# Layer 0's cross-attention queries: one f32 product against three float32r products of high and low parts

**Profile.** The page is one execution under the profiler, slowest core; times in us unless marked ns, Lnnn a source line. Parts: engine busy times, 40 slices in busy tenths (PEclk is TensorE's granted clock), DMA queues, the critical chain, the costliest instruction groups (busy, mean ns, idle before and its releaser), DMA issues. The chain is left out here.

```text
span 3113.6 us, 56242 instructions
## 1 busy us (share of the span) xinstructions
PE 2929.6 (94%) x20598; PEld 2068.3 (66%) x20598; DVE 2234.7 (72%) x4843; ACT 1805.5 (58%) x3254; POOL 1323.8 (43%) x1923
## 2 busy tenths in 40 slices
PE   5899999999999999799999898999999999999998
PEld 3566666666666666566666565676766666676776
DVE  4788888888888876333111296589999999999886
ACT  5788888888888874211111143555565566556553
POOL 4567677777677763100000163133334333433332
PEclk7999999999999999899999998999999999999999
DMA  7777777777777774533333354654434444453330
GB/s 156 150 117 117 110 119 116 111 116 114 118 115 120 108 104 111 202 108 116 127 102 110 112 183 128 144 98 85 84 69 79 84 78 74 76 92 65 61 51 18
DMA packets 303523, 330.85 MB, mean 106 GB/s; under 512 B 36534, under 2 KB 280102, under 8 KB 303248
## 3 DMA queue, kind: packets, MB, share of 16 engines
q1 hardware_dynamic: 288848, 303.19, 52.2%
q0 software_dynamic: 6144, 15.68, 1.5%
q10 hardware_dynamic: 8256, 8.39, 0.8%
HBM read 110.60 MB, written 65.08 MB: 56 GB/s over the span
## 5 line engine op out<-in xcount | busy, mean ns | idle before, releaser
L654 DVE TENSOR_REDUCE xa_mx<-bank 128x2 f32<-128x512 f32 x1024 | 668.3, 687 | 127.8 <-PE bank L644 124.9
L733 ACT ACTIVATE xa_p<-bank 128x512 f32<-128x512 f32 x1024 | 567.9, 597 | 207.2 <-PE bank L723 203.2
L1084 ACT ACTIVATE xa_p<-bank 128x384 f32<-128x384 f32 x512 | 235.3, 497 | 79.7 <-PE bank L1072 77.1
L2195 POOL DMA_INDIRECT sa_y<-expert_out,sa_s x64 | 68.3, 1067 | 499.0 <-DMA expert_out<-ex_y 481.3
L752 PE MATMUL bank<-xa_p,xa_v 128*32 128x256 f32 x4096 | 267.2, 384 | 0.3 <-DVE xa_p L742 0.3
L579 POOL TENSOR_TENSOR xa_pk<-ex_w,xa_pk 128x512 bf16<-128x512 f32 x32 | 37.0, 1157 | 529.8 <-ACT xa_pk L565 529.8
L1971 ACT ACTIVATE ex_h<-bank,ex_b 128x512 f32<-128x512 f32 x64 | 44.0, 687 | 362.3 <-PE bank L1960 362.3
L742 DVE TENSOR_SCALAR xa_p<-xa_p 128x1024 f32<-128x1024 f32 x256 | 181.7, 710 | 74.8 <-ACT xa_p L733 73.4
L1093 POOL TENSOR_SCALAR_AFFINE_SELECT xa_p<-xa_p 128x256 f32<-128x256 f32 x512 | 198.5, 409 | 65.2 <-ACT xa_p L1084 64.6
L1990 PE MATMUL bank<-ex_w,ex_h 128*128 128x256 f32 x1024 | 224.8, 380 | 1.2 <-issue 0.9
L1960 PE MATMUL bank<-ex_xt,ex_w 128*128 128x512 f32 x512 | 223.9, 595 | 0.7 <-ACT ex_xt L1951 0.7
(11 more groups left out here) (306 smaller groups left out, 6605.5 us busy)
## 6 DMA issues: line engine op xcount, KB each, us to landing
ex_w<-ra_parts SPq DMA_DIRECT2D x384, 128.0 KB, 4.4
xa_ks<-xa_pk SPq DMA_DIRECT2D x384, 128.0 KB, 4.6
ex_w<-in_L_ffn_W SPq DMA_DIRECT2D x32, 1024.0 KB, 7.1
xa_qs<-xa_pq SPq DMA_DIRECT2D x192, 128.0 KB, 4.6
ex_w<-xa_pq SPq DMA_DIRECT2D x192, 128.0 KB, 4.4
ra_x<-in_x SPq DMA_DIRECT2D x32, 256.0 KB, 7.3
xa_ctx<-in_ctx_t SPq DMA_DIRECT2D x64, 128.0 KB, 2.1
queue<-zeros ACTq DMA_DIRECT2D x4, 2048.0 KB, 11.3
```

The source lines that it names most:

```text
L654: c.nc.vector.tensor_reduce(c.xa.row_max[:, :, n], halves(c.banks[2 + n % 2]), AX.X, ALU.max).then_inc(s.max_taken, 1)
L733: c.nc.scalar.activation(c.xa.p_beside[:, n // 2 % 4, :, n % 2, :], halves(c.banks[n % 2]), ACT.Exp, scale=SCALE).then_inc(s.exp, 1)
L1084: c.nc.scalar.activation(c.xa.p_after[:, n // 2 % 4, n % 2, 0:S + P], c.banks[n % 2][:, 0:S + P], ACT.Exp, scale=1.0 / math.sqrt(2.0 * DH) ...
```

**Old kernel.**

| | before |
|---|---|
| time, median of 3 (us) | 3117.89 (3117.68 to 3119.97) |
| the profiled execution's own time (us) | 3115.8 |
| its span (us) | 3113.6 |
| PE busy | 2929.6 us (94%) |
| PE weight loads busy | 2068.3 us (66%) |
| DVE busy | 2234.7 us (72%) |
| ACT busy | 1805.5 us (58%) |
| POOL busy | 1323.8 us (43%) |
| mean granted TensorE clock | 0.985 |
| PE, DVE, ACT busy from 400 to 500 us | 94.77, 83.34, 86.17 us of 100 |

**Computes.**

```python
def _layernorm(x, axis=-1, eps=1e-05):
    m = jnp.mean(x, axis=axis, keepdims=True)
    v = jnp.var(x, axis=axis, keepdims=True)
    return (x - m) / jnp.sqrt(v + eps)

def _L0_xattn_ref(query, key_value, Wq, bq, Wk, bk, Wv, bv, Wo, bo):
    ...
    q = (query @ Wq + bq).reshape(B, Nq, H, D).transpose(0, 2, 1, 3)
    k = (key_value @ Wk + bk).reshape(B, Nkv, H, D).transpose(0, 2, 1, 3)
    v = (key_value @ Wv + bv).reshape(B, Nkv, H, D).transpose(0, 2, 1, 3)
    attn = jnp.einsum('bhqd,bhkd->bhqk', q, k) * scale
    attn = jnp.clip(attn, -CLAMP, CLAMP)
    attn = jax.nn.softmax(attn, axis=-1)
    ...
    x = jnp.einsum('bhqk,bhkd->bqhd', attn, v).reshape(B, Nq, Cq)
    return x @ Wo + bo
```

**Modification.** The normalised tokens and Wq are each held as two float32r tiles: the high part is a copy rounded to float32r, the low part is what remains of the f32 value. The query product becomes the sum of three products (high by high, low weights by high tokens, high weights by low tokens), accumulated in the same bank. Per sequence that is 12 matmuls of 128x128 by 128x256 in place of 4 in f32. ACT writes the high part of the tokens where it copied them before, and a new step of DVE, at slot 1440, subtracts it from the bank to make the low part. PE waits for that step before the queries. Wq is split once at the start. Slots of the other steps are as they were.

```diff
@@ -6,6 +6,7 @@
 import concourse.mybir as mybir
 
 F32 = mybir.dt.float32
+F32R = mybir.dt.float32r
 BF16 = mybir.dt.bfloat16
 F16 = mybir.dt.float16
 I32 = mybir.dt.int32
@@ -226,6 +227,10 @@
 
     c.dve.wait_ge(*c.consts.made)
     c.dve.wait_ge(c.loaded, 16 * c.loads)
+    c.dve.wait_ge(c.wx.split_high, 1)
+    c.step(c.dve_made, nc.vector.tensor_tensor(c.wx.Wq_low[:, :, :], c.wx.Wq_raw[:, :, :], c.wx.Wq_high.bitcast(F32)[:, :, :],
+                                               ALU.subtract))
+    c.wx.split_made = c.all_of(c.dve_made)
     for k in range(KC):
         c.step(c.dve_made, nc.vector.tensor_scalar(c.wx.bv_wide[:, k, :], c.consts.ones[:, :], c.wx.bv[:, k:k + 1], None, ALU.mult))
     c.wx.widened = c.all_of(c.dve_made)
@@ -246,6 +251,7 @@
     s = x.s = Box()
 
     s.ln, s.pow, s.xn_turned, s.xn_t = (c.sem("xa_" + n) for n in ("ln", "pow", "xnT", "xnt"))
+    s.xn_low = c.sem("xa_xn_low")
     s.ctx_in = c.pair("xa_ctx_in")
     s.q_made, s.k_made, s.v_made = (c.sem("xa_" + n) for n in ("qproj", "kproj", "vproj"))
     s.v = c.sem("xa_v")
@@ -270,7 +276,11 @@
 def cross_tiles(c, layer):
 
     x = c.xa
-    x.xn, x.xn_t = c.sb(f"xa{layer}_xn", [P, TC, D]), c.sb(f"xa{layer}_xnt", [P, KC, S])
+    x.xn = c.sb(f"xa{layer}_xn", [P, TC, D])
+    if layer:
+        x.xn_t = c.sb("xa1_xnt", [P, KC, S])
+    else:
+        x.xn_high, x.xn_low = c.sb("xa0_xnh", [P, KC, S], F32R), c.sb("xa0_xnl", [P, KC, S], F32R)
     x.stats, x.mv = c.sb(f"xa{layer}_stats", [P, TC, 6]), c.sb(f"xa{layer}_mv", [P, TC, 2])
     x.var, x.rstd = c.sb(f"xa{layer}_var", [P, TC]), c.sb(f"xa{layer}_rstd", [P, TC])
     x.rest_q, x.parts_q = c.sb(f"xa{layer}_rq", [P, KC, S]), c.sb(f"xa{layer}_pq", [P, 3, KC, S], BF16)
@@ -342,7 +352,20 @@
     c.pe.wait_ge(s.ln, 4 * b + 4)
     c.pe.wait_ge(*c.bank_out[bank])
     turn(c, bank, c.xa.xn, [P, P]).then_inc(s.xn_turned, 1)
-    c.bank_out[bank] = (s.xn_t, b + 1)
+    c.bank_out[bank] = (s.xn_low, b + 1) if b < B else (s.xn_t, b + 1)
+
+
+def act_xa_xn_high(c, bank, b):
+    s = c.xa.s
+    c.act.wait_ge(s.xn_turned, b + 1)
+    c.act.wait_ge(s.q_made, b)
+    c.nc.scalar.activation(c.xa.xn_high[:, :, :], halves(c.banks[bank]), ACT.Copy).then_inc(s.xn_t, 1)
+
+
+def dve_xa_xn_low(c, bank, b):
+    s = c.xa.s
+    c.dve.wait_ge(s.xn_t, b + 1)
+    c.nc.vector.tensor_tensor(c.xa.xn_low[:, :, :], halves(c.banks[bank]), c.xa.xn_high.bitcast(F32)[:, :, :], ALU.subtract).then_inc(s.xn_low, 1)
 
 
 def act_xa_xn_t(c, bank, b):
@@ -406,6 +429,26 @@
     c.pe.wait_ge(*c.bank_out[bank])
     token_matmuls(c, bank, c.xa.ctx[b % 2], c.wy.Wv).then_inc(s.v_made, 1)
     c.bank_out[bank] = (s.v_copied, b - B + 1)
+
+
+def split_matmuls(c, bank, left, right):
+
+    ps = c.banks[bank]
+    for m in range(KC):
+        for n, (a, b) in enumerate(((0, 0), (1, 0), (0, 1))):
+            for k in range(KC):
+                last = c.nc.tensor.matmul(ps[:, m * S:(m + 1) * S], left[a][:, k, m * P:(m + 1) * P], right[b][:, k, :],
+                                          start=(n + k == 0), stop=(n + k == 3))
+    return last
+
+
+def pe_xa_split_queries(c, bank, b):
+    s = c.xa.s
+    c.pe.wait_ge(s.xn_low, b + 1)
+    c.pe.wait_ge(*c.wx.split_made)
+    c.pe.wait_ge(*c.bank_out[bank])
+    split_matmuls(c, bank, (c.wx.Wq_high, c.wx.Wq_low), (c.xa.xn_high, c.xa.xn_low)).then_inc(s.q_made, 1)
+    c.bank_out[bank] = (s.rest_q, b + 1)
 
 
 def pe_xa_queries(c, bank, w, b):
@@ -874,7 +917,10 @@
     c.xa.keeps = [c.ra.sine[:, n].rearrange("p a c s -> p a (c s)") for n in range(2)]
     begin_loads(c, "layer0_in")
     w.Wv, w.Wo = load_weights(c, "wa_v", d["L0_attn_v_w_t"], D), load_weights(c, "wa_o", d["L0_attn_out_w_t"], D)
-    x.Wq, x.Wk, x.Wv, x.Wo = (load_weights(c, "wx0_" + n, d["L0_xattn_" + n], D) for n in ("Wq", "Wk", "Wv", "Wo"))
+    x.Wk, x.Wv, x.Wo = (load_weights(c, "wx0_" + n, d["L0_xattn_" + n], D) for n in ("Wk", "Wv", "Wo"))
+    x.Wq_high, x.Wq_low, x.Wq_raw = c.sb("wx0_Wqh", [P, KC, D], F32R), c.sb("wx0_Wql", [P, KC, D], F32R), c.xa.rest_q
+    x.split_high = c.sem("wx0_split", 1)
+    load(c, x.Wq_raw[:, :, :], d["L0_xattn_Wq"].rearrange("(k p) n -> p k n", p=P))
     y.Wv = w.Wv
     x.bq, x.bk, x.bv = (load_small(c, "bx0_" + n, [P, KC], d["L0_xattn_b" + n]) for n in "qkv")
     x.bo, x.bias = load_small(c, "bx0_o", [P, D], d["L0_xattn_bo"].partition_broadcast(P)), c.sb("bx0_all", [P, D])
@@ -1467,7 +1513,7 @@
         for b, _ in due(n, period, (2040,)):
             pe_xa_turn(c, 6, b)
         for b, _ in due(n, period, (2120,)):
-            pe_xa_queries(c, 6, c.wx, b)
+            pe_xa_split_queries(c, 6, b)
         for b, _ in due(n, period, (2296,)):
             pe_xa_values(c, 6, c.wx, b)
         for b, k in due(n, period, (2616, 2632, 2648, 2656, 2672, 2688, 2704, 2728, 2744, 2768, 2784, 2800, 2824, 2840, 2864, 2880)):
@@ -1519,6 +1565,8 @@
             dve_xa_stats(c, c.ra.x1[b % 4], c.ra.s.added, b + 1, b)
         for b, _ in due(n, period, (1368,)):
             dve_xa_normed(c, c.ra.x1[b % 4], b)
+        for b, _ in due(n, period, (1440,)):
+            dve_xa_xn_low(c, 6, b)
         for b, _ in due(n, period, (1512,)):
             dve_xa_rest_q(c, 6, c.wx, b)
         for b, k in due(n, period, (1704, 1712, 1728, 1736, 1744, 1752, 1760, 1768, 1776, 1784, 1808, 1816, 1824, 1832, 1848, 1856)):
@@ -1571,7 +1619,7 @@
         for b, _ in due(n, period, (1240,)):
             act_xa_middle_k(c, b)
         for b, _ in due(n, period, (1344,)):
-            act_xa_xn_t(c, 6, b)
+            act_xa_xn_high(c, 6, b)
         for b, _ in due(n, period, (1400,)):
             act_xa_high_q(c, 6, c.wx, b)
         for b, _ in due(n, period, (1432,)):
@@ -1670,6 +1718,8 @@
     act_ra_xn_t(c, 0)
     dve_ra_index(c, 0)
     act_ra_sines(c, 0)
+    c.act.wait_ge(c.loaded, 16 * c.loads)
+    c.nc.scalar.activation(c.wx.Wq_high[:, :, :], c.wx.Wq_raw[:, :, :], ACT.Copy).then_inc(c.wx.split_high, 1)
     c.pe.wait_ge(c.loaded, 16 * c.loads)
     pe_ra_values(c, 0)
     pool_more_constants(c)
```

**After the run.** New time over old: 1.0197, so slower.

| | before | changed |
|---|---|---|
| time, median (us) | 3118.93 (3117.68 to 3120.39) | 3179.30 (3178.41 to 3185.03) |
| the profiled execution's own time, and its span (us) | 3115.8, 3113.6 | 3185.03, 3183.3 |
| PE busy (us, share of the span) | 2929.6 (94%) | 2934.7 (92%) |
| DVE busy | 2234.7 (72%) | 2273.7 (71%) |
| ACT busy | 1805.5 (58%) | 1811.4 (57%) |

The ratio is 1.0197, with a 95% interval of 1.018 to 1.0215. That is 60.4 us by the medians. The share of PE's busy time fell from 94% to 92%, and the clock did not fall: PE has not become slower, it waits more.

What follows compares the result with a forecast made beforehand. DVE, not PE, was taken to set the time just behind the queries: 1.6 us in about 31 rounds (50 us), plus about 1 us for splitting weights, less 9 us, gave 3160 us, 8 times in 10 between 3118 and 3183.

Steps and rivals of the forecast that it cites:

- What sets the time around the queries: Phase a, just behind the queries: DVE, nearly without a gap since 427.91, sets the time, not PE.
- DVE's wait for its input: DVE's new step, at 429.2 by the slots, stands still 0.95 us until ACT ends at 430.15.
- DVE's own work: DVE's added step on a 128x512 f32 bank, priced like a reduction of that size at 0.65 us.
- The shorter queries: Query product on PE: 1.83 us falls to 1.3 us at bf16 rate; the 0.5 us ends in the wait at 433.54.
- float32r at half the rate: Queries on PE: twelve matmuls take 2.6 us, adding some 0.4 us a round, 12 us.
- a stall of 1.5 us: PE ahead of the queries: stalls some 1.5 us for the DVE reduction behind the new step.
- Splitting the weights at the start: Start of the kernel: splitting the weights adds about 1 us.
- the size of DVE's delay: DVE in phase a: 1.6 us later in each of about 31 rounds, 50 us.
- the 9 us taken off: Rest of the phase a round: waits elsewhere may take up some of DVE's delay, 9 us off the sum.

**Why the prediction was right, and where a term was too small.**

The kernel became slower by 60 us. The forecast was 3160 us, 42 us slower, 8 times in 10 between 3118 and 3183. The measured 3179 us lie inside, 4 us from the upper end. The way and the mechanism were forecast; one term was missing and one was taken off without need, and both made the forecast too low, so that the range held the result only just.

The main cause is the new step of VectorE (DVE), which subtracts the high part of the tokens from the bank, and its place in DVE's fixed order. Added alone to the kernel before, with the f32 product unchanged, that step made it 2.03% slower (1.0186 to 1.022), as much as the whole change does. With that step left out and all twelve float32r matmuls kept (the third product takes the high part again), the time was 0.9993 of before (0.9983 to 1.0002).

- **What sets the time around the queries.** The forecast said DVE, not TensorE (PE): PE's products for the row maxima wait there for DVE's reductions, and DVE works nearly without a gap. This held. In the kernel before it showed only in the weight loads, which waited 30.0 us for those reductions between 100 and 1100 us; the products themselves waited 0.9 us. With the new step PE stands still for 1.38 us ahead of the queries behind a reduction that the step holds back, and a round of phase a rose from 36.36 to 38.41 us.
- **DVE's wait for its input.** The forecast read from the slots that the step would stand ready before ACT had made the high part, and priced the wait at 0.95 us. It is 0.99 us. With the high part made two exponentials earlier on ACT, and nothing else changed, the loss fell from 2.0% to 0.42% (0.27 to 0.56). Some half of that gain is this wait, and the rest is the term below that was left out.
- **DVE's own work.** It was priced at 0.65 us, from a reduction of the same size in PSUM. It takes 0.692 us.
- **The shorter queries.** The forecast was 1.3 us for twelve float32r matmuls in place of 1.83 us, if they ran at the rate of bf16. They take 1.51 us, so the saving is 0.3 us and not 0.5 us. It made no difference, as forecast: behind the queries PE waits for the attention output `xa_o`, which DVE makes, for 0.72 us, against 0.42 us where the queries are f32 and the new step is there too. For float32r at half the rate the forecast named 0.4 us more a round. That does not follow from its own terms: queries of 2.6 us, 0.77 us longer than before, behind a stall of 1.5 us, with DVE moved by 1.6 us, would come to 0.67 us. The case did not arise.
- **Splitting the weights at the start.** It was priced at about 1 us. The kernel with the split and without the new step is no slower than before, so no cost of it can be measured.
- **The step that failed: the size of DVE's delay.** The forecast moved all of DVE's later work by 1.6 us a round (wait and work), and took 9 us off for waits that might absorb some. A round grew by 2.05 us, and by 2.18 us without the shorter first and last rounds. The term left out is a slowdown of other instructions of DVE: the two normalisations of `ra_xn` (`tensor_scalar` of 128x256 f32) behind the reductions took 1.05 us together before and take 1.69 us now, as means over that stretch. Delayed, they run beside GpSimd's f32 `tensor_tensor`, which began after them before.

The table sets the terms against the round for every kernel, as means over the rounds between 100 and 1100 us (us a round).

| kernel | wait of the new step | the step | the normalisations | the three, against before | the round, against before |
|---|---|---|---|---|---|
| before | none | none | 1.05 | | 36.54 |
| changed | 0.92 | 0.69 | 1.69 | +2.25 | 38.72, +2.18 |
| the step alone, f32 products | 0.90 | 0.69 | 1.68 | +2.22 | 38.60, +2.06 |
| high part made earlier | 0.06 | 0.69 | 0.85 | +0.55 | 36.92, +0.38 |
| without the step | none | none | 1.08 | +0.03 | 36.63, +0.09 |
| step placed later | 0.00 | 0.68 | 0.88 | +0.51 | 37.82, +1.28 |

In the first four changed kernels the three terms come within 0.2 us of the round. The last one has another path: there PE itself waits for the low part at the queries, 38.1 us in 27 rounds, 1.41 us each. With the missing term and without the 9 us taken off, the forecast would have been 3117.9 + 31 x 2.25 + 1 = 3189 us, 10 us too high, as the first and last rounds grow by less.

Why the normalisations take longer can be read from single records. Here is the second of the two, and GpSimd's instruction beside it, in the changed kernel and then in the kernel before (start, duration).

```profile
449.28 1.22 POOL L1081 TENSOR_TENSOR ra_parts<-ra_sine,ra_parts 128x512 f16<-128x512 f32 x1 [0.84 <-ACT ra_parts L1073]
449.43 1.34 DVE L1006 TENSOR_SCALAR ra_xn<-ra_x,ra_mv,ra_rstd 128x256 f32<-128x256 f32 x1
```

```profile
431.55 0.56 POOL L1093 TENSOR_SCALAR_AFFINE_SELECT xa_p<-xa_p 128x256 f32<-128x256 f32 x1
431.70 0.67 DVE L960 TENSOR_SCALAR ra_xn<-ra_x,ra_mv,ra_rstd 128x256 f32<-128x256 f32 x1
```

GpSimd's instructions end at 450.50 and 432.11, and the normalisations end 0.27 and 0.26 us later. In the traces of the six kernels, between 100 and 1100 us, a GpSimd instruction ends during the second normalisation in 77 rounds, and each time the normalisation ends 0.25 to 0.26 us after it. In the other 86 rounds it takes 0.48 to 0.54 us. So the normalisation is held until GpSimd's instruction has ended, and it costs more beside the `tensor_tensor` (1.2 us long) than beside the `affine_select`s (0.4 to 0.56 us). No run changed GpSimd's work alone.

The Trainium skill, page "GPSIMD Engine Reference", section 8 (Key points), says that GpSimd shares its interfaces to SBUF with VectorE, in contention with VectorE's instructions in a 2-port mode or with two inputs in SBUF. The trace agrees for the instructions without an input in SBUF: the reductions from PSUM, which beside a busy GpSimd take 1.88 / 3 = 0.63 us each in the changed kernel, are not held. The normalisations have one input tensor in SBUF and are held; whether they run in a 2-port mode no run here shows.

**What to carry to other kernels.**

When a change takes work off the busiest engine and gives a little to another, look at the place where it acts, not at the shares: PE was busy 94% of the time and yet 0.3 us less of it per round were worth nothing, while 0.7 us of new work on an engine 83% busy cost 2 us a round. In a fixed order between engines, price a new step as the wait for its input plus its work plus what its followers now run beside (here two normalisations that GpSimd's longer instruction holds, 0.64 us a round), and see whose result the bottleneck needs next. Moving the producer of that input ahead of two steps on a third engine gave back 49 of the 60 us here, so try the slots before giving up the idea.

**What the runs showed of the hardware that was not expected.**

A `tensor_scalar` of DVE on 128x256 f32 in SBUF does not run at a lower speed beside GpSimd; it stands until the instruction that GpSimd has under way has ended, and ends 0.25 to 0.26 us later, in all 77 rounds where the two met in this way.

Float32r matmuls of 128x128 by 128x256 took 1.51 / 12 = 0.126 us each where f32 ones took 1.83 / 4 = 0.458 us in the kernel before, 3.6 times as long, and 1.72 / 4 = 0.43 us where the new step alone was added to it. The f32 ones leave two records each and the float32r ones one. The view of the tile names the records of the second kind f32 as well:

```profile
L440 PEld LDWEIGHTS bank<-xa_xnh,wx_Wql x128: 187/188/331, 67.6 to 1260.0; 128*128 128x128 f32 x128
L440 PE MATMUL bank<-xa_xnh,wx_Wql x128: 277/281/415, 67.8 to 1260.1; 128*128 128x256 f32 x128
```

The weight load of one lasts 188 ns in these records, 1.5 times the distance between two matmuls, and the loads overlap each other and the products. Three products in float32r thus took 0.83 of the time of one in f32.
